# Shared stage of a one-core decoder kernel: next block turned early, routing beside the second layer, experts' first rows made in the last block

**Profile.** How to read it: one execution, slowest core, us unless ns; L and a number is a source line. 1 busy time by engine, 2 the same in 40 slices (tenths; PEclk the granted TensorE clock), 3 DMA queues, 4 the chain that set the end, 5 groups by cost and what they waited for, 6 DMA issues and landing times. The chain is left out here.

```text
span 3090.0 us, 48114 instructions
## 1 busy us (share of the span) xinstructions
PE 2762.3 (89%) x18398; PEld 1544.3 (50%) x18398; DVE 1662.0 (54%) x2725; ACT 1520.5 (49%) x3644; POOL 1145.6 (37%) x918
## 2 busy tenths in 40 slices
PE   5989887899999979999999588888789999999998
PEld 3554543444444447777777345545334444444443
DVE  5788875555454436565655378887443233342331
ACT  3888884222222236666666278887333222322221
POOL 1444451444444456666666234444001011210111
PEclk9999998999999999999999799999889999999999
DMA  4011004111111249999999401012210000000000
GB/s 143 19 34 63 32 15 154 42 42 42 42 42 42 83 139 281 295 282 294 285 284 285 97 15 56 29 42 83 96 45 1 28 28 1 28 28 28 28 1 28
DMA packets 152275, 277.79 MB, mean 90 GB/s; under 512 B 19952, under 2 KB 28912, under 8 KB 152048
## 3 DMA queue, kind: packets, MB, share of 16 engines
q1 hardware_dynamic: 115184, 207.39, 19.3%
q0 software_dynamic: 36864, 67.34, 10.4%
HBM read 198.86 MB, written 75.89 MB: 89 GB/s over the span
## 5 line engine op out<-in xcount | busy, mean ns | idle before, releaser
L761 POOL TENSOR_TENSOR at_p<-at_s,at_rs 128x1024 f32<-128x1024 f32 x128 | 243.1, 1899 | 507.9 <-DVE at_rs L678 489.0
L1202 POOL DMA_INDIRECT ids<-sh_tk,sh_su x256 | 253.3, 990 | 356.8 <-PE sh_g L53 115.7
L53 PE MATMUL sh_gu<-sh_zT,sh_wgu 128*128 128x512 f16 x1536 | 342.1, 382 | 17.6 <-DVE sh_a L1155 16.9
L53 PE MATMUL ex_gu<-ex_xT,ex_h 128*128 128x256 f16 x3072 | 347.9, 273 | 1.7 <-ACT ex_xT L1386 0.8
L53 PEld LDWEIGHTS ex_gu<-ex_xT,ex_h 128*128 128x128 f16 x3072 | 301.4, 98 | 51.1 <-issue 1.1
L571 ACT ACTIVATE at_s<-at_s,at_mx 128x154 f32<-128x154 f32 x768 | 316.2, 424 | 0.2
L2021 POOL TENSOR_TENSOR fe_prodT<-fe_pp,fe_prodT 128x512 f16<-128x512 f32 x64 | 76.8, 1201 | 630.3 <-ACT fe_prodT L1788 630.3
L1479 POOL DMA_INDIRECT xp<-ex_oo,ex_to x128 | 241.6, 1888 | 176.7 <-ACT ex_oo L1416 134.9
L53 PEld LDWEIGHTS sh_gu<-sh_zT,sh_wgu 128*128 128x128 f16 x1536 | 149.6, 99 | 198.7 <-issue 26.4
L415 PE MATMUL at_g<-id,at_p 128*128 128x128 f32 x1280 | 209.9, 292 | 30.3 <-POOL at_p L762 27.5
L1424 DVE SCALAR_TENSOR_TENSOR ex_h<-ring,ex_h 128x1024 f16<-128x1024 f32 x128 | 151.1, 1222 | 150.7 <-ACT ex_h L1375 150.7
(11 more groups left out here) (267 smaller groups left out, 4823.4 us busy)
## 6 DMA issues: line engine op xcount, KB each, us to landing
ring<-L_ffn_expert_gate_up_w SPq DMA_DIRECT2D x64, 1024.0 KB, 7.6
ring<-L_ffn_expert_down_w SPq DMA_DIRECT2D x64, 512.0 KB, 8.7
ring<-x SPq DMA_DIRECT2D x24, 1024.0 KB, 7.5
x<-ring SPq DMA_DIRECT2D x16, 1024.0 KB, 5.2
zrows<-sh_zs SPq DMA_DIRECT2D x32, 256.0 KB, 2.0
xp<-ring SPq DMA_DIRECT2D x8, 1024.0 KB, 5.3
ring<-xp SPq DMA_DIRECT2D x8, 1024.0 KB, 7.3
out<-ring SPq DMA_DIRECT2D x8, 1024.0 KB, 5.1
```

The costliest lines, as they stand in the source:

```text
L53: mm = nc.tensor.matmul(out, lhs(a, k), rhs(b, k), start=start and i == 0 and j == 0, stop=stop and i == n - 1 and j == 2)
L761: e.tensor_tensor(main, sb_[:, :, 0:P], rb[:, :, None].broadcast_to([P, HH, P]), ALU.mult)
L1202: e.indirect_dma_start(ids, bass.IndirectOffsetOnAxis(slotu[b % 2][:, t, j:j + 1], 0), pair[b % 2][:, t, j, :], None, bounds_check=SLOTS - ...
```

**Old kernel.**

| what | us |
|---|---|
| time, median of 3 (3087.77 to 3096.0) | 3088.44 |
| the profiled execution's own time | 3091.76 |
| its span | 3090.0 |
| TensorE matmuls busy, of the span | 2762.3 |
| VectorE busy | 1662.0 |
| ScalarE busy | 1520.5 |
| GpSimd busy | 1145.6 |
| first hidden product of the shared stage starts at | 518.7 |
| last output of the shared stage (VectorE) starts at | 1114.96 |
| first expert product starts at | 1129.30 |
| the 48 products of expert 0's first layer, and of expert 1's | 7.46, 5.40 |
| one output tile of the second layer to the next (VectorE, 659.81 to 664.99) | 5.18 |
| the choice of experts, first to last operation (676.02 to 681.04) | 5.02 |
| one scatter to the next on GpSimd (1104.07 to 1105.35) | 1.28 |
| mean granted TensorE clock of the whole span | 0.955 |

**Computes.**

```python
gu = x @ shared_gate_up_w
shared = _silu(gu[:, :Is]) * gu[:, Is:] @ shared_down_w
shared = shared * jax.nn.sigmoid(x @ shared_gate_w)
logits = x @ gate_w
probs = jax.nn.softmax(logits.astype(jnp.float32), axis=-1)
w, idx = jax.lax.top_k(probs, TOP_K)
w = (w / jnp.sum(w, axis=-1, keepdims=True)).astype(x.dtype)
...
pos = jnp.take_along_axis(jnp.cumsum(onehot, axis=0) - 1, e_flat[:, None], axis=1)[:, 0]
slot = jnp.minimum(pos, CAPACITY)
buf = jnp.zeros((E, CAPACITY + 1, H), x.dtype).at[e_flat, slot].set(x[tok])
gu_e = jnp.einsum('ech,ehf->ecf', buf, expert_gate_up_w)
act = _silu(gu_e[..., :I]) * gu_e[..., I:]
out_e = jnp.einsum('eci,eih->ech', act, expert_down_w)
y = out_e[e_flat, slot] * w_flat[:, None]
```

**Change tried.** TensorE turns (transposes) the tiles of the next block behind slices 3 to 6 (in block 0: 4 to 7) in place of 5 to 7 and after. `choose` stands ahead of the block's four outputs on VectorE, the position products between TensorE's second and third output tile, and the slot arithmetic is spread between VectorE's outputs (block 0 keeps both within its slices). The shared gate's factor has two buffers. GpSimd paces its scatters from slice 1 on (of the last block: up to slice 7). The loads of the rows are issued a block earlier. The last low half is waited for only by the last products of the first output tile. In the last block's second layer the kernel also makes the indices from `ex_rows`, splits the weights of expert 0, and gathers the rows of experts 0 and 1. The barrier at the end of the stage is by semaphores alone, and each engine ahead of it waits for its own last results. The core of the diff (helpers that are only moved are left out):

```diff
-def shared_and_route(nc, K, H, before, dst, zrows, ids, sync_ahead):
+def shared_and_route(nc, K, H, before, dst, zrows, ids, X):
...
-        sg = sb("sg", [P, TPB], F32)
+        sg = [sb(f"sg{i}", [P, TPB], F32) for i in range(2)]
...
+        look = lambda b: 2 if b == 0 else 1
...
-                    if f == (1 if b else 2):
-                        positions(b)
-                    if b + 1 < NB and f >= 5:
-                        turn((b + 1) * TPB + f - 5)
+                    if b == 0 and f == 3:
+                        positions(0)
+                    if b + 1 < NB and 0 <= f - look(b) - 2 < TPB:
+                        turn((b + 1) * TPB + f - look(b) - 2)
                 if b + 1 < NB:
-                    turn((b + 1) * TPB + 3)
                     logits(b + 1)
-                e.wait_ge(s["alo"], FB * b + FB)
                 if b == 0:
                     e.wait_ge(s["w_lo"], len(pieces))
                 for t in range(TPB):
                     n = TPB * b + t
                     out = bank(("f", n), (s["x_out"], n + 1))
-                    split3(nc, out[:, :], lambda h, k: actT[:, h, k, t * P:(t + 1) * P],
-                           lambda h, k: wdn[:, h, k, :], range(FB)).then_inc(s["f_mm"], 1)
+                    second = lambda ks, first, last: split3(
+                        nc, out[:, :], lambda h, k: actT[:, h, k, t * P:(t + 1) * P], lambda h, k: wdn[:, h, k, :], ks,
+                        start=first, stop=last)
+                    if t == 0:
+                        e.wait_ge(s["alo"], FB * b + FB - 1)
+                        second(range(FB - 1), True, False)
+                        e.wait_ge(s["alo"], FB * b + FB)
+                        mm = second(range(FB - 1, FB), False, True)
+                    else:
+                        mm = second(range(FB), True, True)
+                    mm.then_inc(s["f_mm"], 1)
+                    if t == 1 and b + 1 < NB:
+                        positions(b + 1)
+                    elif t == 1:
+                        X.tensor_slots([gu[i][:, 0, 0:P] for i in range(2)])
+            e.wait_ge(s["f_mm"], TPB * NB)
...
-                    if nxt and f == 3:
+                    if nxt and f == look(b):
                         nrm.scalar_deviation(b + 1)
-                    if nxt and f >= 4:
-                        high((b + 1) * TPB + f - 4)
-                    if nxt and f >= 5:
-                        turned((b + 1) * TPB + f - 5)
+                    if nxt and 0 <= f - look(b) - 1 < TPB:
+                        high((b + 1) * TPB + f - look(b) - 1)
+                    if nxt and 0 <= f - look(b) - 2 < TPB:
+                        turned((b + 1) * TPB + f - look(b) - 2)
                 if nxt:
                     choose(b + 1)
+            X.scalar_weights(0)
+            e.wait_ge(s["ahi"], FB * NB)
...
+            def slots(b):
...
+            def own_slots(b, part):
+
                 shape = [P, TPB, TOPK, E]
-                if b == 0:
-                    e.wait_ge(s["ids_in"], 16)
-                e.tensor_tensor(eq[:, :, :, :], iexp[:, None, None, :].broadcast_to(shape),
-                                idxf[:, :, :, None].broadcast_to(shape), ALU.is_equal).then_inc(own, 1)
-                e.wait_ge(own, next(own_steps))
-                e.tensor_tensor(eq[:, :, :, :], eq[:, :, :, :], slot[:, :, None, :].broadcast_to(shape), ALU.mult
-                                ).then_inc(own, 1)
-                e.wait_ge(own, next(own_steps))
+                if part == 0:
+                    if b == 0:
+                        e.wait_ge(s["ids_in"], 16)
+                    e.tensor_tensor(eq[:, :, :, :], iexp[:, None, None, :].broadcast_to(shape),
+                                    idxf[:, :, :, None].broadcast_to(shape), ALU.is_equal).then_inc(s["eq"], 1)
+                    return
+                if part == 1:
+                    e.wait_ge(s["eq"], 2 * b + 1)
+                    e.tensor_tensor(eq[:, :, :, :], eq[:, :, :, :], slot[:, :, None, :].broadcast_to(shape), ALU.mult
+                                    ).then_inc(s["eq"], 1)
+                    return
+                e.wait_ge(s["eq"], 2 * b + 2)
...
-                    if f == (1 if b else 2):
-                        positions(b)
-                    if nxt and f == 3:
-                        nrm.vector_stats(b + 1)
-                        nrm.vector_rstd(b + 1)
-                    if nxt and f >= 4:
-                        nrm.vector_z((b + 1) * TPB + f - 4)
-                        nrm.vector_low((b + 1) * TPB + f - 4)
-                    if nxt and f >= 5:
-                        turned((b + 1) * TPB + f - 5)
+                    if nxt and 0 <= f - look(b) - 1 < TPB:
+                        nrm.vector_z((b + 1) * TPB + f - look(b) - 1)
                     e.wait_ge(s["ahi"], k + 1)
                     e.tensor_tensor(actT[:, 1, f, :], act32[k % 2][:, :], actT[:, 0, f, :], ALU.subtract
                                     ).then_inc(s["alo"], 1)
+                    if nxt and f == look(b):
+                        nrm.vector_stats(b + 1)
+                        nrm.vector_rstd(b + 1)
+                    if nxt and 0 <= f - look(b) - 1 < TPB:
+                        nrm.vector_low((b + 1) * TPB + f - look(b) - 1)
+                    if nxt and 0 <= f - look(b) - 2 < TPB:
+                        turned((b + 1) * TPB + f - look(b) - 2)
+                    if b == 0 and f == 3:
+                        slots(0)
+                    elif b == 0 and f >= 4 and f < 7:
+                        own_slots(0, f - 4)
                 if nxt:
-                    turned((b + 1) * TPB + 3)
+                    choose(b + 1)
                 x = nrm.block(b)
                 for t in range(TPB):
                     n = TPB * b + t
                     e.wait_ge(s["f_mm"], n + 1)
-                    e.scalar_tensor_tensor(x[:, t, :], bank_of["f", n][:, :], sg[:, t:t + 1], x[:, t, :],
+                    e.scalar_tensor_tensor(x[:, t, :], bank_of["f", n][:, :], sg[b % 2][:, t:t + 1], x[:, t, :],
                                            ALU.mult, ALU.add).then_inc(s["x_out"], 1)
-                if nxt:
-                    choose(b + 1)
+                    if nxt and t == 1:
+                        slots(b + 1)
+                        own_slots(b + 1, 0)
+                    elif nxt and t == 2:
+                        own_slots(b + 1, 1)
+                        own_slots(b + 1, 2)
+                    elif t == 1:
+                        X.vector_slots([gu[i][:, 0, 0:P] for i in range(2)])
+                        X.vector_weights(0)
+            e.wait_ge(s["x_out"], TPB * NB)
...
-                paces = [(s["gu_mm"], FB * b + f) for f in range(3, FB + 1)]
+                first, last = {0: (7, FB), 1: (5, FB), NB - 1: (1, FB - 1)}.get(b, (1, FB))
+                paces = [(s["gu_mm"], FB * b + f) for f in range(first, last + 1)]
                 if b + 1 < NB:
                     paces += [(s["f_mm"], TPB * b + t) for t in range(1, TPB + 1)]
-                    paces += [(s["gu_mm"], FB * (b + 1) + f) for f in range(1, 3)]
+                if b == 0:
+                    paces += [(s["gu_mm"], FB + f) for f in range(1, 5)]
...
                 e.wait_ge(scat[i], 16 * TPB * TOPK * (NB // 2))
-            e.tensor_tensor(K.idle[:, 0:1], K.idle[:, 1:2], K.idle[:, 1:2], ALU.add)
+                e.wait_ge(s[f"zst{i}"], 16 * (NB * TPB // 2))
+            X.gpsimd_first(zrows)
...
+            def rows(b):
+
+                if b >= NX:
+                    e.wait_ge(*H.stored(b - NX))
+                else:
+                    e.wait_ge(s["w_lo"], 3 + b)
+                nrm.sync_load(b, src)
+
+            rows(1)
             for b in range(NB):
+                if b + 2 < NB:
+                    rows(b + 2)
                 if b + 1 < NB:
-                    if b + 1 >= NX:
-                        e.wait_ge(*H.stored(b + 1 - NX))
-                    else:
-                        e.wait_ge(s["w_lo"], 4 + b)
-                    nrm.sync_load(b + 1, src)
                     for t in range(TPB):
                         keep_rows((b + 1) * TPB + t)
                 else:
-                    sync_ahead()
+                    X.sync_ahead(H, ids)
...
-        nc.all_engine_barrier()
+        nc.all_engine_barrier(sem_only=True)
...
+    def tensor_slots(self, banks):
+        self.nc.tensor.wait_ge(self.s["ids_in"], 16)
+        for a, bank in enumerate(banks):
+            self.nc.tensor.transpose(bank, self.rows[:, :, a], self.K.id32[:, :]).then_inc(self.s["ids_mm"], 1)
+
+    def vector_slots(self, banks):
+        v = self.nc.vector
+        v.wait_ge(self.s["ids_mm"], 2)
+        v.tensor_scalar(self.idxu[:, :], banks[0], float(T - 1), None, ALU.min).then_inc(self.s["idx"], 1)
+        v.tensor_copy(self.to[:, :], banks[0])
+        v.tensor_copy(self.wt[:, :], banks[1]).then_inc(self.s["idx"], 1)
+
```

(90 more changed lines are left out.)

**Predicted.** TensorE sets the shared stage's pace, busy 69.2 of 75 us a block. Seven changes of block at 7.0 us give 49, plus 3 plus 11 makes 63 us, from 3088 to 3025; predicted 3026 us, range 3015 to 3043.

**Outcome.** Run time went down by 2.4%.

The kernel after takes 3018.5 us (median of 4 runs, 3016.54 to 3021.52) against 3091.76 us for the kernel before (4 runs, 3087.77 to 3096.0): a ratio of 0.9764, 95% interval 0.9744 to 0.9783. The profiled span falls from 3090.0 to 3014.8 us, by 75.2 us.

| mark, us from the span's start | before | after | earlier by |
|---|---|---|---|
| first hidden product of the shared stage | 518.68 | 517.32 | 1.4 |
| last output of the shared stage | 1114.96 | 1053.44 | 61.5 |
| first expert product | 1129.30 | 1056.87 | 72.4 |
| second expert's first product | 1138.48 | 1065.66 | 72.8 |
| end of the span | 3090.0 | 3014.8 | 75.2 |

The account below looks back on a forecast made before the run.

Parts of the forecast that it names:

- The waits of 5.8 us a change: Shared stage, change of blocks: TensorE's idle 3.12 us before the last low half, 0.90 before router product, 1.76 for VectorE.
- The slower clock behind them: Shared stage, change of blocks: mean clock 0.95, 3.7 us lost rate, of which 1.2 us taken for the busy part.
- The choice of experts: VectorE, second layer: lasts 5.0 us, less than two tiles (10.4 us) made before positions need it, so stays hidden.
- The last block's wait of 2.79 us: End of the shared stage: TensorE's wait for the last low half goes, 3 us in the sum.
- The passage to the experts: Last shared output to first expert product, 14.3 us before: 11 us gained; barrier, turn, copy, perhaps slow start remain.
- Nothing later would absorb the gain: After the shared stage: the experts' stage starts earlier as a whole, and nothing later was seen to absorb it.
- The way to the other side: Late scatters and list, fuller VectorE delay turns and second layer; 8 us a block, 3098 us; slower by over 0.3%: 0.02.

**Why the prediction was right, and which terms were too small.**

The main cause of the shorter time is that TensorE no longer stands still at the change of blocks in the shared stage, and so no longer works at a lower clock behind two of the waits there, the 3.12 us ahead of the last turn and the 0.90 us ahead of the router product. The period of a block fell from 74.45 to 66.29 us, 8.2 us in each change. Of these 5.5 us is waiting and 2.7 us is work that itself did not change and took less time. The stage as a whole gave 60.2 of the 75.2 us by which the span fell, and the passage to the experts 11.3.

Point by point:

- **The waits of 5.8 us a change (3.12, 0.90 and 1.76 us) would go.** They did from block 1 on: 5.8 us a block before, 0.3 after. With the turns alone put back late in the kernel after, the waits of 3.12 and 0.90 us came back, and it took 3049.37 us and not 3018.5. In block 0 waits of 2.60 and 3.04 us are left.
- **The slower clock behind them was put at 1.2 us a change.** This is the term that was too small. It was an assumed share of 3.7 us of lost rate, with no row behind it. The second layer alone lost 1.0 us on the average (21.9 us where 20.88 is full rate), and the router product in front of it, whose 48 products went from 2.80 to 1.64 us, another 1.2. With both waits of the kernel before filled by spare products whose results nothing reads, and nothing else changed, a period fell by 2.36 us and the kernel by 15.3 us, though TensorE did 126 products more. Seven changes at 8.2 us make 57 us and not 49; with the 2.8 us of the last block that is the 60.2 us measured for the stage.
- **The choice of experts would stay hidden beside the second layer.** It did. VectorE had waited 9.30 us for the first output; the choice now fills that wait, and TensorE waits for none of it.
- **The last block's wait of 2.79 us would go.** It did.
- **The passage to the experts would give 11 us.** It gave 10.9 us to the first expert product. With the indices, first weights and first gathers put back behind the barrier the passage took 11.7 us in place of 3.4 and the kernel 3028.83 us. A slow start was allowed for, and it stayed: 7.07 us for the first expert's products after, 5.40 for the second's.
- **Nothing later would absorb the gain.** None was seen. From the last scaling of an expert's output to the end the six profiles here take 1362.0 to 1369.7 us with the same code (1367.2 before, 1366.0 after), so a few us of any difference between two runs are not the change's.
- **The way to the other side, a late list of tokens and a VectorE that holds back the turns,** did not happen in this kernel: the list was there for TensorE between its second and third output tile. But the second half is real: with the early turn alone in the kernel before, VectorE was held by slot arithmetic and statistics from 697.56 to 713.74 us, TensorE waited 8.90 us ahead of the first turn, and the kernel took 3122.84 us against 3089.72. The price given for it, 3098 us, does not come out of its own terms: 8 us lost less 5.8 saved in seven blocks makes 15 us, or 3104.
- **Neither part can be priced without saying where the other stands.** The early turn loses 33 us without the moved routing, and given the moved routing it is worth 31 us. The moved routing helps without the early turn too: with the turns put back late, the period was 72.36 us against 74.45.

The sum was 63 us. The time fell by 73 us from the median measured beside it, and by 70 from the 3088 that the sum started at. The changes of block gave 8 us more than forecast, and the 3.7 us outside the two stages were forecast by nothing and lie within the spread of unchanged code given above. The time, 3018.5 us, lies in the range given (3015 to 3043), toward its low end; that it does is owed to the width of the range as well as to the sum.

The products' own rates show the two levels of the clock. Before, the 48 router products of 65 columns start over 2.60 us (650.62 to the next at 653.22), 54 ns each; after, over 1.48 us, 31 ns. The Trainium skill, "TensorE: Matmul & The Clock Gate", section "Wait — 56ns, not 53.3ns?", gives the distance of starts as the columns over 1.2 GHz when slow, and as the columns over 2.4 GHz plus 2.5 ns when fast. For 65 columns that makes 54 and 30 ns, an estimate by this page; the traces are within 1.3 ns of it.

The same page of the Trainium skill says under "What's actually happening" that activity releases the engine's clock and idleness lowers it. The runs bear this out: over six periods of the kernel before the granted clock was 0.96, and 1.00 once spare products filled two of its waits. But not every wait lowered it, as the last section shows.

**What to carry to other kernels.**

Price a wait of TensorE at its length plus what the work behind it loses in rate, and read that loss from the rows behind each wait: the waits of 3.12 and 0.90 us, 4.0 together, cost 6.1 us, and a wait of 1.76 us in the same blocks cost only its length. Before a chain is moved earlier, look at what its slowest engine does in the slices that it moves into: the same early turn gained 31 us or lost 33, depending on whether VectorE had been cleared first. At the end of a stage, move the gathers ahead of the barrier and not just the arithmetic: with both put back behind it, waiting for the gathered rows was 6.75 of the 11.7 us. The two were not tried apart.

**What the runs showed of the hardware.**

More work made the kernel faster: 126 spare products in the waits took 15.3 us off. Where the clock dropped, it went with a wait and not with a place in the program: it stood behind the last turn in the kernel before (router product 2.80 us), and behind the first turn when the wait was moved there (24 products in 7.34 us), with the router product at 1.64 us.

Not every wait was followed by a drop. In the kernel before, TensorE waited 1.76 us in each block but the first, and 48 products behind that took 10.52 us, as without a wait; behind the wait of 2.79 us in the last block 96 products took 20.89 us, against 20.88 without one. At the first change of block TensorE waited 3.04 us ahead of the router product in the kernel after, which then took 1.64 us; with the early turn alone in the kernel before it waited 3.03 us at the same place, and the product took 2.80.

Nor was a drop the same each time. Behind the same waits of 3.12 and 0.90 us the last turn itself took 0.61 us at some changes of the kernel before and 1.01 at others, and the period ran from 73.7 to 74.9 us. At the passage to the experts TensorE waited 1.59 and 0.83 us after the change and the first expert's products took 7.07 us; with the turns alone put back late it waited 1.58 and 0.83 us there and they took 5.40. What decides in these cases was not tried and stays open, as do the 5.0 us by which that same kernel was shorter in the stages behind the passage.
